# Three linear message passes of a four-layer graph network: sums held in eight PSUM banks instead of being added group by group in SBUF

### What is the reference?

```python
def _L1_gnn_ref(h, weight, w_comp, root_weight, bias, src, dst, rel_type):
    W = (w_comp @ weight.reshape(B, I * O)).reshape(R, I, O)
    proj = jnp.einsum('ni,rio->nro', h, W)
    msg = proj[src, rel_type]
    agg = jax.ops.segment_sum(msg, dst, num_segments=h.shape[0])
    return jax.nn.relu(h @ root_weight + agg + bias)

def gcn_conv(x, src, dst, W, b, n_nodes):      # layer 2, twice, self loops included
    h = x @ W.T
    deg = jax.ops.segment_sum(ones, dst, num_segments=n_nodes)
    dinv = jnp.where(deg > 0, jax.lax.rsqrt(deg), 0.0)
    msg = h[src] * (dinv[src] * dinv[dst])[:, None]
    return jax.ops.segment_sum(msg, dst, num_segments=n_nodes) + b
# ... each followed by a layer norm over the whole graph and a relu
```

### What does the change do?

The sums of a linear pass stay in PSUM. All eight banks are one tensor; bank i stands for nodes 384·i to 384·i+511, so that neighbours overlap by 128 nodes and any window of 128 nodes lies in one bank. A table in SBUF gives each tile's column in the banks; TensorE loads four of these for each group and multiplies straight into place, with no clear and no wait for VectorE. VectorE builds only the one-hots of a pass, up to 12 groups ahead. At the end of a pass it copies the banks to SBUF and adds the overlaps; for layer 2 the copy also multiplies by the inverse root degree. The self loops of layer 2 are multiplied into the banks at the start of a pass. The ring of gathered rows grows from 9 to 19 groups.

```diff
-    LRING = 9
-    AHEAD = 4
+    LRING = 19
+    LONE = 12
+    BANK, STEP, NBANK = 512, 512 - P, 8
...
+        banks = ctx.enter_context(nc.psum_tensor("banks", [P, NBANK * BANK], f32))
+        by_bank = banks[:].rearrange("p (i n) -> p i n", n=BANK)
...
@@ gpsimd
             attention_gathers(0, ATT[0])
-            pool.wait_ge(S["fin_psum"], NBK)
-            pool.memset(numS[:, 0:NV], 0.0).then_inc(S["zeroed"], 1)
             linear_gathers(1, LIN[0])
...
@@ vector
+            def bank_places():
+                step = prod[0:1, 0, 0:T].bitcast(i32)
+                then(dve.tensor_copy(tile_bankI[:], baseI[:]))
+                for i in range(1, NBANK):
+                    then(dve.tensor_scalar(step, baseI[:], i * STEP, P, ALU.is_ge, ALU.mult))
+                    last = tt(tile_bankI[:], tile_bankI[:], step, ALU.add)
+                    if i < NBANK - 1:
+                        then(last)
+                last.then_inc(S["spans_ready"], 1)
             def linear(p):
...
-                for k in range(AHEAD):
-                    onehots(k)
-                for k in range(NG):
-                    K = NG * p["k"] + k
-                    if k + AHEAD < NG:
-                        onehots(k + AHEAD)
...
-                    if k % 4 == 0:
-                        held["base"] = load_values(dve, span_baseI[0:1, k:k + 4], f"lin_span_{K}", 4, N)
-                    dve.wait_ge(S["rows_used"], K + 1)
-                    if k:
-                        dve.wait_ge(S["lin_used"], K)
-                    w = ds(held["base"][k % 4], SPAN)
-                    tt(numS[:, w], numS[:, w], NU[k % 2][:], ALU.add).then_inc(S["lin_used"], 1)
-                dve.wait_ge(S["lin_used"], NG * (p["k"] + 1))
+                for k in range(NG):
+                    K = NG * p["k"] + k
+                    if k >= LONE:
+                        dve.wait_ge(S["rows_used"], K - LONE + 1)
+                    tt(Sl[k % LONE], iota_j[:].unsqueeze(1).broadcast_to([P, TPG, P]),
                        dstP[:, TPG * k:TPG * k + TPG].unsqueeze(2).broadcast_to([P, TPG, P]),
                        ALU.is_equal).then_inc(S["s_ready"], 1)
...
+                dve.wait_ge(S["rows_used"], NG * (p["k"] + 1))
+            def relation_sums():
+                dve.tensor_copy(numT[:, 0:TOP].rearrange("p (i n) -> p i n", n=STEP), by_bank[:, :, 0:STEP])
+                then(dve.tensor_copy(numT[:, TOP:NV], by_bank[:, NBANK - 1, STEP:BANK]))
+                over = numT[:, STEP:TOP].rearrange("p (i n) -> p i n", n=STEP)[:, :, 0:P]
+                tt(over, over, by_bank[:, 0:NBANK - 1, STEP:BANK], ALU.add).then_inc(S["numT_ready"], 1)
+            def graph_conv_sums(j):
+                real = N - TOP
+                dve.scalar_tensor_tensor(numT[:, 0:TOP].rearrange("p (i n) -> p i n", n=STEP), by_bank[:, :, 0:STEP], 1.0,
+                                         dinvT[:, 0:TOP].rearrange("p (i n) -> p i n", n=STEP), ALU.mult, ALU.mult,
+                                         accum_out=small[:, 8:9])
...
             def graph_layer(j):
                 for q in range(NCHK):
...
-                    tt(numS[:, w], QXf[q % 2][:, 0:CH[q][1] - CH[q][0]], dinvT[:, w], ALU.mult).then_inc(S["gcn_pre_used"], 1)
+                    tt(numS[:, w], hT[:, w], dinvT[:, w], ALU.mult).then_inc(S["scaled_ready"], 1)
                 linear(LIN[1 + j])
-                tt(numS[:, N:NV], numS[:, N:NV], dinvT[:, N:NV], ALU.mult)
-                dve.scalar_tensor_tensor(numT[:, 0:N], numT[:, 0:N], 1.0, dinvT[:, 0:N], ALU.mult, ALU.mult,
-                                         accum_out=small[:, 0:1]).then_inc(S["gsum_ready"], 1)
+                graph_conv_sums(j)
@@ tensor
+            def open_banks(p):
...
+                for i in range(NBANK):
+                    own = BANK if i == NBANK - 1 else STEP
+                    mm(by_bank[:, i, 0:own], (G1T, G2T)[k - 1][:], numT[:, STEP * i:STEP * i + own], True, False)
+                    if own < BANK:
+                        mm(by_bank[:, i, own:BANK], zeros_w[:], fpen[:, 0, :], False, False)
             def linear(p):
                 for k in range(NG):
                     K = NG * p["k"] + k
-                    off = offsets(k, f"lin_off_{p['k']}")
-                    if K >= 2:
-                        pe.wait_ge(S["lin_used"], K - 1)
-                    clear(NU[k % 2], P)
+                    at = load_values(pe, tile_bankI[0:1, TPG * k:TPG * k + TPG], f"place_{K}", TPG, NBANK * BANK - P)
+                    if k == 0:
+                        open_banks(p)
                     pe.wait_ge(S["s_ready"], SBASE[3 + p["k"]] + k + 1)
                     pe.wait_ge(lgathered[K % LRING], 16 * TPG * (K // LRING + 1))
                     for t in range(TPG):
-                        last = mm(NU[k % 2][:, ds(off[t], P)], lrows[:, TPG * (K % LRING) + t, :], Sl[:, k % GPC, t, :],
-                                  False, t == TPG - 1)
+                        last = mm(banks[:, ds(at[t], P)], lrows[:, TPG * (K % LRING) + t, :], Sl[k % LONE][:, t, :],
+                                  False, False)
+                    if k == NG - 1:
+                        for i in range(NBANK):
+                            last = mm(by_bank[:, i, 0:1], zeros_w[:], fpen[:, 0, 0:1], False, True)
                     last.then_inc(S["rows_used"], 1)
-            def self_loops(j):
...
```

More of the change, by code:

```diff
@@ L62, in gnn_stack_kernel @@
     SBN = 3
-    LRING = 9
-    AHEAD = 4
+    LRING = 19
+    LONE = 12
+    BANK, STEP, NBANK = 512, 512 - P, 8
+    LAST = (NBANK - 1) * STEP
+    TOP = NBANK * STEP
+    assert TOP < N <= LAST + BANK <= NV
     HEADS, HD = 4, D // 4
@@ L128, in gnn_stack_kernel @@
         span_baseI = sb("group_span_base", [1, NG], i32)
+        tile_bankI = sb("tile_place_in_banks", [1, T], i32)
         tile_offI = sb("tile_offsets_in_span", [1, T], i32)
@@ L185, in gnn_stack_kernel @@
         wcomp = sb("relation_coefficients", [P, NREL * NBASE])
[L188 to L193, removed]
+        at_ones = LRING * TPG * D
+        at_part = RSLOTS[1] * TPG * 2 * D - NP
+        at_stage = at_part - 4096
+        assert at_ones + (LONE - 8) * TPG * P <= at_part and RSLOTS[0] * TPG * 132 <= RSLOTS[1] * TPG * 2 * D
+        lrows = ring[:, 0:at_ones].rearrange("p (t w) -> p t w", w=D)
+        dinvT = ring[:, at_part:at_part + NP]
         stage = ring[:, at_stage:at_part]
-        Sl = stage.rearrange("p (g t j) -> p g t j", t=TPG, j=P)
         edge_part = ring[:, at_part:at_part + NV].rearrange("p (b d) -> p b d", d=D)
-        squares = ring[:, at_part:at_part + N]
+        squares = ring[:, 0:N]
+        more_ones = ring[:, at_ones:at_ones + (LONE - 8) * TPG * P].rearrange("p (g n) -> p g n", n=TPG * P)
+        Sl = ([Sb[:, i].rearrange("p t j -> p (t j)") for i in range(SBN)] + [prod[:, i, :] for i in range(2)]
+              + [ST[:, i, :] for i in range(2)] + [msg[:, 0].rearrange("p t d -> p (t d)")]
+              + [more_ones[:, i, :] for i in range(LONE - 8)])
+        Sl = [x.rearrange("p (t j) -> p t j", j=P) for x in Sl]
+        tails = prod[:].rearrange("p a n -> p (a n)")[:, 0:(NBANK - 1) * P].rearrange("p (i n) -> p i n", n=P)
         W1nat, W2nat, g1nat, g2nat = (prod[:, 0, m * D:(m + 1) * D] for m in range(4))
@@ L221, in gnn_stack_kernel @@
         wx = hT[:].rearrange("p (b d) -> p b d", d=D)
[L223 to L226, removed]
+        banks = ctx.enter_context(nc.psum_tensor("banks", [P, NBANK * BANK], f32))
+        NU = [banks[:, BANK * i:BANK * (i + 1)] for i in range(2)]
+        MID = banks[:, BANK * 2:BANK * 3]
+        MTB = banks[:, BANK * 3:BANK * 4]
         HP = [MID, MTB]
-        QXf = [q[:].rearrange("p t w -> p (t w)") for q in QX]
+        QXf = [banks[:, BANK * (4 + 2 * i):BANK * (6 + 2 * i)] for i in range(2)]
+        QX = [q.rearrange("p (t w) -> p t w", w=256) for q in QXf]
+        by_bank = banks[:].rearrange("p (i n) -> p i n", n=BANK)
         names = """query_pads_stored tstored0 tstored1 tstored2 tstored3 tstored4 staged_odd part_ready ext_zeroed edge_ready
@@ L238, in gnn_stack_kernel @@
             alpha_ready xT_ready scans_ready rows_ready rowscan_ready cols_ready M_ready MT_ready am_ready
-            delta_ready fac_psum ident_ready wprep_done we_ready r0_ready tab_kept rescaled gsum_done lin_used p_ready fac_ready msg_ready s_ready nu_ready nu_used factors_ready
+            delta_ready fac_psum ident_ready wprep_done we_ready r0_ready tab_kept rescaled gsum_done p_ready fac_ready msg_ready s_ready nu_ready nu_used factors_ready
             zeroed stats_ready sqrt_done norm_ready h_row hT_psum hT_block tab_psum staged stored0 stored1
-            gcn_pre_psum gcn_pre_used
+            scaled_ready
             blk_copied fin_psum fin_used ext_psum  deg_psum deg_sqrt
@@ L394, in _ @@
             tables_stored(0)
+            sp.wait_ge(S["spans_ready"], 1)
             sp.wait_ge(S["query_pads_stored"], 32)
@@ L722, in _ @@
```

(69 more changed lines are left out.)

### What did one profiled run look like?

The page is one execution under the profiler, slowest core; times in us unless marked ns, Lnnn a source line. Parts: engine busy times, 40 slices in busy tenths (PEclk is TensorE's granted clock), DMA queues, the critical chain, the costliest instruction groups (busy, mean ns, idle before and its releaser), DMA issues.

```text
span 4525.9 us, 43874 instructions
## 1 busy us (share of the span) xinstructions
PE 2195.0 (48%) x12256; PEld 1753.6 (39%) x12460; DVE 1862.3 (41%) x3954; ACT 589.7 (13%) x1289; POOL 2643.4 (58%) x2561
## 2 busy tenths in 40 slices
PE   2156676772323343223433323426666572666666
PEld 1145555532222333222322322225455452554555
DVE  4025444732222332222222212426666581666667
ACT  1122121130000020000100000222222211222220
POOL 0656666126666636676466666256667635666763
PEclk9987677875565665555655556658878785788887
DMA  3223232131111111111111111145545424555551
GB/s 72 64 58 62 62 64 60 20 133 45 47 47 47 41 42 44 46 48 45 41 50 47 46 47 45 59 130 137 141 133 143 135 64 132 139 141 139 147 142 49
DMA packets 345055, 356.71 MB, mean 79 GB/s; under 512 B 125614, under 2 KB 267637, under 8 KB 344821
## 3 DMA queue, kind: packets, MB, share of 16 engines
q0 software_dynamic: 93184, 219.12, 18.0%
q1 hardware_dynamic: 245494, 132.86, 11.3%
q10 hardware_dynamic: 6148, 1.93, 0.2%
HBM read 323.81 MB, written 30.05 MB: 78 GB/s over the span
## 4 chain that ended last, share of the span: by engine, by line
another core or an unknown queue 40%; PE 25%; DVE 17%; issue 11%; SPq 3%; ACT 1%; DMA 1%; DVEq 1%; POOL 1%; ACTq 0%; POOLq 0%
PE NU L1135 11%; PE QX L1135 8%; PE MTB L1135 5%; DVE sums_transposed L698 4%; SPq L389 2%; DVE messages L698 2%; DVE edge_node_onehot L698 2%; DVE query_key_products L698 1%; DVE extra_sums_transposed L698 1%; DVE scan_scores L876 1%; PE MID L1135 1%; DVE gathered_rows L698 0%; POOL gathered_rows L461 0%; DVEq L698 0%
## 5 line engine op out<-in xcount | busy, mean ns | idle before, releaser
L447 POOL DMA_INDIRECT gathered_rows<-key_value_rows,src_index x832 | 933.0, 1121 | 542.4 <-issue 248.6
L461 POOL DMA_INDIRECT gathered_rows<-gcn_rows,src_index x832 | 805.1, 968 | 480.9 <-issue 243.9
L698 DVE TENSOR_TENSOR sums_transposed<-sums_transposed,NU 128x512 f32 x624 | 425.4, 682 | 1524.1 <-remote 1232.9
L1135 PE MATMUL NU<-start_penalty,zero_weights 128*128 128x512 bf16 x420 | 208.0, 495 | 988.3 <-DVE sums_transposed L698 757.9
L447 POOL DMA_INDIRECT gathered_rows<-gat_rows,src_index x416 | 443.2, 1065 | 362.7 <-DMA gat_target_scores<-gathered_rows 122.1
L1135 PE MATMUL QX<-query_window,node_edge_onehot 128*128 128x132 f32 (+1 forms) x2496 | 446.6, 323 | 365.7 <-issue 193.7
L1135 PE MATMUL NU<-gathered_rows 128*128 128x128 f32 x2496 | 482.7, 358 | 247.7 <-DVE sums_transposed L698 191.4
L1135 PEld LDWEIGHTS QX<-query_window,node_edge_onehot 128*128 128x128 f32 x2496 | 396.2, 239 | 432.0 <-issue 383.0
L1135 PEld LDWEIGHTS NU<-start_penalty,zero_weights 128*128 128x128 bf16 x624 | 78.1, 125 | 1246.4 <-DVE sums_transposed L698 974.8
L461 POOL DMA_INDIRECT gathered_rows<-relation_rows,src_relation_index x416 | 402.4, 967 | 208.0 <-issue 120.1
L1135 PEld LDWEIGHTS NU<-gathered_rows 128*128 128x128 f32 x2496 | 479.7, 270 | 53.9 <-issue 31.0
(11 more groups left out here) (245 smaller groups left out, 1796.7 us busy)
## 6 DMA issues: line engine op xcount, KB each, us to landing
query_window<-query_rows SPq DMA_DIRECT2D x832, 66.0 KB
dst_in_window_row<-dst_in_window SPq DMA_DIRECT2D x156, 256.0 KB
gathered_rows<-gcn_rows,src_index POOLq DMA_INDIRECT x832
gathered_rows<-key_value_rows,src_index POOLq DMA_INDIRECT x832
relation_rows<-gathered_rows SPq DMA_DIRECT2D x25, 512.0 KB, 2.6
gathered_rows<-gat_rows,src_index POOLq DMA_INDIRECT x416
query_window<-gat_target_scores SPq DMA_DIRECT2D x416, 2.0 KB
gathered_rows<-relation_rows,src_relation_index POOLq DMA_INDIRECT x416
```

Of the source, the lines that this page charges most:

```text
L447: pool.indirect_dma_start(out=rows_of(a, s)[:, t, :], out_offset=None, in_=a["table"], in_offset=bass.IndirectOffsetOnAxis(ap=srcI[:, TPG ...
L461: pool.indirect_dma_start(out=lrows[:, TPG * (K % LRING) + t, :], out_offset=None, in_=p["table"], in_offset=bass.IndirectOffsetOnAxis(ap= ...
L698: return dve.tensor_tensor(o, x, y, op)
L1135: return pe.matmul(o, l, r, start=start, stop=stop)
```

### How long did it take before?

| | us |
|---|---|
| median of 3 runs | 4535.18 (4532.91 to 4545.39) |
| profiled execution, its own time | 4527.73 |
| span of its profile | 4525.9 |
| PE busy (matmul) | 2195.0 (48%) |
| VectorE (DVE) busy | 1862.3 (41%) |
| GpSimd (POOL) busy | 2643.4 (58%) |
| mean granted TensorE clock | 0.706 |

### What happened to the run time?

Run time stayed within half a per cent, up by 0.31%.

The changed kernel takes 4545.67 us (median; 4534.47 to 4556.33) against 4532.91 us before: ratio 1.0031, 95% interval 1.0022 to 1.0040. It is 0.3% slower. The forecast was 4363 us, with a range of 4335 to 4515; the time lies beside the 4555 us of the opposite case that the forecast named. The profiled execution after has a span of 4548.9 us.

A forecast was written before the change was run, and what follows sets the result against it. The prediction took GpSimd's issuing of gathers, with stalls on a full ring, to set the linear passes' length. It summed 4535 - 192 (stalls) + 20 (read-outs) = 4363 us, between 4335 and 4515.

The forecast's parts named there:

- opposite case: Linear passes: stalls are GpSimd's own or the transfers' and stay, 4535 + 20 = 4555 us; no separate chance.
- Unhindered, a gather costs 0.947 + 0.30 = 1.25 us, so a pass can take 520 us: Linear passes: one gather's issue plus the gap before it take about 1.25 us, 520 us for 416 gathers.
- GpSimd's 191.9 us of stalls: Relation pass: 56 GpSimd stalls totalling 191.9 us were taken for a full 9-group ring; nearly all should go.
- the term of 192 us: Linear passes: the saving from stalls that go, 192 us subtracted from 4535 us.
- Groups come late because TensorE and VectorE hand two banks to and fro: Linear passes: this exchange delays used groups, an add waiting 9.96 us; the change removes it.
- VectorE's adds are off the path: Linear passes: VectorE's adds, 0.682 us each, do not set the length of the pass.
- The read-outs of eight banks add 20 us: End of each linear pass: exposed copies and overlap adds cost 6.7 us, about 20 us for three passes.
- slower had 0.12 and same 0.10: Whole kernel: chances given to its direction, faster 0.78, same 0.10, slower 0.12.

### Why was the prediction wrong?

The main cause of the outcome: beside GpSimd's indirect gathers the linear passes advance at about 1.40 us a gather, and the change touches neither the number nor the kind of gathers. 416 × 1.40 = 582 us a pass; measured were 588.5, 588.8 and 587.3 us before and 585.2, 586.6 and 596.5 us after. With plain loads by SyncE in place of the gathers the kernel took 3366.9 us.

- **Unhindered, a gather costs 0.947 + 0.30 = 1.25 us, so a pass can take 520 us.** This is the step that failed. It took GpSimd's time to issue for the cost of a gather. With TensorE's products taken out, so that no ring could fill, the first 190 or so gathers of a pass did start 1.252 us apart, and all later ones 1.400 us apart on average, with many issues lengthened from 0.95 to 1.10 us and more; the relation pass took 555.6 us, not 520, and the kernel 4463.29 us. Even a consumer that costs next to nothing would not have brought the predicted 4363 us.
- **GpSimd's 191.9 us of stalls in the three passes are the ring being full, and go when the ring has more room and no bank has to be added.** The first half held, the second did not: of the term of 192 us in the sum, 13.6 came. After the change GpSimd stalls 178.3 us, and a stall of 13.16 us ends 0.23 us after the start of a one-hot that waited for a used group. But taking stalls away does not shorten a pass: 416 gathers × 3 passes × 1.25 us are 1560 us of the 1768.3 us that the three passes took after, and the stalls are 178.3 of the 208 us left over. With GpSimd slowed to 1.36 us a gather the stalls fell to 27.8 us, and the passes took 588.7, 587.3 and 596.6 us all the same. With 9 groups of room instead of 19, in the otherwise changed kernel, stalls were 168.6 us and the passes 587.9, 586.2 and 594.9 us.
- **Groups come late because TensorE and VectorE hand two banks to and fro.** VectorE's wait of 9.96 us for a used group was the place where TensorE's lateness showed, not its cause. Without a single add in the pass, groups still end 22.40 us apart for stretches of 90 us, 1.40 us for each of their 16 instructions (8 matmuls and 8 weight loads), while TensorE's gaps are put down to "issue". With the same 64 KB loaded by SyncE in place of each gather a group takes 1.92 us and no such stretch appears. The Trainium skill's page "SBUF — State Buffer", section "Who interferes with whom", says that PE and ACT never wait on anyone and that DMA never contends with a compute engine; it speaks of the ports of SBUF. SyncE's loads, at 130 GB/s beside the same products, agree with the second. Beside GpSimd's gathers TensorE was held up, but no run shows that it was at a port of SBUF.
- **VectorE's adds are off the path.** Right: 312 of them, 214.3 us, went from the passes, and the passes stayed.
- **The read-outs of eight banks add 20 us.** Too much: from the last use of rows to the next stage's first gather, the three passes together went from 158.3 to 162.8 us, 4.5 us more.
- **The opposite case** (the stalls are GpSimd's own or the transfers' and stay, 4555 us) was in part right in the reason: the limit comes with the gathers, though the stalls themselves were the ring's. That its time lies near is partly luck: its 20 us were for read-outs, which cost 4.5. It had no chance of its own; slower had 0.12 and same 0.10.

Where the 0.3% come from: in the two profiled executions (4525.9 and 4548.9 us, 23.0 us apart; the medians of the timed runs are 12.8 us apart) the first pass starts 5.6 us later, first gather to last use grows by 10.9 us over three passes, the joints between a pass and the next stage by 4.5 and the attention by 2.5 us. Of the 10.9 us, 7.9 are one instruction: the first gather of the second graph pass took 8.86 us to issue instead of 0.94.

```profile
2282.66 8.86 POOL L474 DMA_INDIRECT gathered_rows<-gcn_rows,src_index  x1 [45.47 <-DMA gcn_rows<-gathered_rows]
```

That gather was as slow in every run of the changed kernel that issued all gathers or half their rows (8.83 to 8.87 us), and took 7.10 us with one gather of four; why is not shown. With the ring put back to 9 groups the kernel took 4523.23 us, 0.9993 of before (0.9973 to 1.0014), and first gather to last use was 27.6 us less than with 19: the deep ring holds more groups that TensorE has yet to work off when the last gather is out, 19.5 us of tail in the relation pass against 5.3. Without the deep ring the change is worth nothing either way.

What stays open: what it is that holds gathers to 1.40 us in the long run, and how TensorE's instructions are held up meanwhile. The rows themselves are not it, since 64 rows cost nearly what 128 do (581.5 us against 585.2 us a pass). TensorE's work alone is not it, since without products gathers still slow to 1.400 us; but 29.6 of the 65 us by which the relation pass exceeds 520 us went with the products, so they have a part in it. A queue of transfers is not it: without products each gather's rows (a pass's first aside) had landed 2.1 to 3.5 us after its issue began, while the gathers went out at 1.252 us and when they had slowed to 1.400. VectorE's one-hots ran in every one of these runs and were not taken out. Whether TensorE is held in fetching instructions, in reading the places of its products or in signalling their ends was not tried.

### What carries over to other kernels?

Before counting an issuer's stalls as a loss, take away its consumer in a run, or compute the pass at the issuer's spacing late in a long stream: a producer's pace in its first hundred operations need not be its rate (1.252 us became 1.400 here). When every wait in a loop names another engine of the same loop, look for one rate that all of them share; here a deeper ring only moved where the surplus stood, and lengthened the tail. If the access allows it, change the kind of transfer: plain loads of the same size from SyncE's queue took 0.48 us where a gather took 1.41.

### What did the runs show of the hardware?

- With TensorE's products taken out, a stream of indirect gathers by GpSimd starts at 1.252 us each and settles at 1.400 us on average after 180 to 190 of them, in each of three passes, though each gather's rows (a pass's first aside) land 2.1 to 3.5 us after its issue begins throughout. With the products, 64 rows instead of 128 in a gather changed a pass from 585.2 to 581.5 us.
- While GpSimd issues gathers at 1.25 us, the 16 matmuls and weight loads of a group can need 22.40 us, 1.40 us each; with GpSimd paced at 1.36 us, 11.2 to 17.5 us in the slowest stretches. With plain loads from SyncE, at 130 GB/s, a whole group of 16 ends every 1.92 us.
- Plain loads of 64 KB went at 0.48 us each from SyncE's queue. The Trainium skill's page "DMA: Bandwidth & Descriptors", section "Issuing engine by pattern", gives indirect transfers to GpSimd. Here all gathers were GpSimd's, and one took 1.41 us in the passes of the changed kernel.
- A recorded start of a matmul does not date the end of its group. The ninth group's products stand in TensorE's record from 1033.51 us, but the one-hot that waits for the ninth used group starts at 1122.61 us. The ends show in the engines that wait for them: VectorE's one-hots, 22.40 us apart with a 21.71 us wait each, gave the rate away at once.
